# A mamba block with a mixture of experts on eight cores: another order in the prefix, wide input products, the gate's projection moved into the loop

## The chip, the cores and the metric

The kernel runs on the 8 cores of one Trainium2 chip, one program on all of them. The metric is the device time of the slowest core in microseconds; of several executions the median is taken.

## The reference

Two sequences of 2048 tokens with 128 channels. Each token is normalised, and the block adds a mamba layer and a mixture of experts, both of the normalised token, to the input:

```python
xn = layernorm(x)
u, z = split(xn @ W_in.T)                      # 256 channels each
u = silu(causal_conv4(u) + conv_b)
dt_r, B, C = split(u @ W_x.T, [8, 24])         # 8, 16 and 16 columns
dt = softplus(dt_r @ W_dt.T + b_dt)
h[t] = exp(dt[t] * A) * h[t-1] + dt[t] * u[t] * B[t]    # 16 states for each channel
y = (sum over states of h[t] * C[t] + u * D) * silu(z)
mamba = y @ W_out.T
ffn = sum over the best 2 of 8 experts of gate * (gelu(xn @ W1 + b1) @ W2 + b2)
      + gelu(xn @ Ws1 + bs1) @ Ws2 + bs2
out = x + mamba + ffn
```

## The kernel before

Each core owns 512 tokens (OWN) of one sequence and computes the state with which they begin from a window of earlier tokens: up to 112 tokens (NEAR) for the states that forget fast, up to 600 (DEEPER) for the five slowest. Channels lie on the partitions, in two halves h = 0 and 1. There is no exchange between cores.

The order of every engine is written out by hand, with semaphores between them. The program has two parts.

The prefix loads x and normalises it on VectorE (DVE), transposes it on TensorE (PE), projects it to u and z, convolves it (half 0 of OWN by PE, half 1 by DVE, half 0 of NEAR by GpSimd, called POOL, half 1 of NEAR by DVE), takes silu on ScalarE (ACT), projects to x_dbl (the rows of B, C and dt_r), and makes dt by Abs (DVE), Exp and Ln (ACT) and a sum (DVE). dtu is dt times u. B rows are needed on all partitions: for OWN, PE multiplies one-column picks with split_BC, a copy of the rows in three bf16 pieces (spread_B writes PSUM banks spread0 and spread1 in turn); for windows and for C, rows are written to DRAM and read back spread over the partitions (B_near, B_deep, C_all).

The loop has 32 steps k, two (the halves) for each of 16 states, from the one that forgets fastest to the slowest. In each step ACT makes the decay exp(A dt) into one of 12 ring slots (decay), DVE multiplies dtu with the spread B row into PSUM bank bu0 or bu1 (input_term) and scans (scan, into the ring), POOL multiplies with C (hc, 8 slots) and PE adds hc to y by a product with the identity (state_sum). At steps 0, 8, 16 and 22 DVE first scans the windows of a group of states, whose decays ACT has made (window_decays) and whose inputs POOL has made (window_inputs). Everything else is hung on the steps by the tables PE_AT, ACT_AT, PE_FIRST, DVE_AT and POOL_AT: the deep part of the prefix (convolution, x_dbl, dt), the router (route, scale, gating, gates, gatesT), the expert layers (ffn0 to ffn3 and shared, drained by the GELUs) and their gates. A step's background work comes ahead of or behind the step's own instruction on its engine. An engine works off its instructions in order, so a wait holds all that is queued behind it.

The order on DVE in the loop is product, product, scan, scan:

```python
                if k % DC == 0:
                    for h in range(DC):
                        input_term(k + h)
                if k in first_of:
                    window_scan(first_of[k])
```

For readers who follow the names: the first ring scan is the first instruction of line 1020, the input products are line 995, the window scans lines 1005 and 1010, the state sums line 1206, the deep dt line 1053, the warm-up products line 1125, conv_w's products line 1128, raw_near line 1137, POOL's taps lines 562 and 566, and x_dbl's copy by DVE lines 951 (NEAR) and 969 (OWN).

## Time and profile before

| what | us |
|---|---|
| median of three runs | 113.5 |
| lowest and highest | 113.06 and 114.15 |
| the profiled execution | 113.5 |
| its span on core 2, the slowest | 111.7 |
| spans of the eight cores | 108.6 to 111.7 |
| DVE busy in the span of core 2 | 94.4 |
| PE, ACT, POOL busy | 88.1, 72.4, 72.8 |

A span reaches from the first to the last instruction of a core. Busy time is the union of an engine's instructions; an instruction that overlaps the one before it counts once. The rows below have their times in microseconds from the start of the span of their core. In a row by stretch, each engine's busy time has the number of its instructions behind it, PEld is PE's weight load, the clock is the granted share of PE's full clock (1.00 is 2.4 GHz, 0.50 is 1.2 GHz), and the DMA columns are the mean busy share of the 16 DMA engines and GB/s.

### The profile page before, as it was taken

The numbers are of one execution on the slowest core, as the hardware profiler recorded it, in microseconds if no ns is written. First come the engines' busy times: TensorE is split into PE (matmuls) and PEld (weight loads), VectorE is DVE, ScalarE is ACT, GpSimd is POOL, SyncE is SP. The second block draws the span as 40 slices with busy tenths as digits, with TensorE's granted clock in tenths as the row PEclk, the third lists the DMA queues.
The fourth block names the chain that finished last, engine by engine and source line by source line (L and its number), as shares of the span: only waits on it lengthen the run. The fifth ranks groups of instructions, "written<-read, shape, count | busy, mean of one in ns | idle before, by whom it ended". The sixth has DMA issues, their size and how long they took to land.

```text
span 111.7 us, 1148 instructions; the slowest of 8 cores (108.6 to 111.7 us)
## 1 busy us (share of the span) xinstructions
PE 88.1 (79%) x257; PEld 39.6 (35%) x261; DVE 94.4 (84%) x150; ACT 72.4 (65%) x177; POOL 72.8 (65%) x102
## 2 busy tenths in 40 slices
PE   3999999987899849990199997855999934878860
PEld 2434443433453212340124342212438921213750
DVE  0263685875999999999999999999999999999950
ACT  0303316899999996999995789897400699990000
POOL 4070696808605989935998999999920678965500
PEclk9999589999999999999959999996569999999997
DMA  1798000003499000069993300400000000000011
GB/s 34 225 174 245 12 0 0 3 15 79 162 201 345 13 0 0 4 76 128 140 401 128 136 0 0 158 30 0 0 0 0 6 0 0 6 0 0 0 47 62
DMA packets 6071, 7.90 MB, mean 71 GB/s; under 512 B 2092, under 2 KB 3587, under 8 KB 6060
## 3 DMA queue, kind: packets, MB, share of 16 engines
q1 hardware_dynamic: 5752, 7.39, 26.0%
q10 hardware_dynamic: 308, 0.39, 1.1%
q14 instruction: 8, 0.07, 0.2%
q8 instruction: 3, 0.05, 0.2%
HBM read 7.47 MB, written 0.31 MB: 70 GB/s over the span
## 4 chain that ended last, share of the span: by engine, by line
issue 29%; POOL 23%; PE 20%; DVE 19%; ACT 4%; POOLq 0%; DVEq 0%
POOL hc L686 16%; PE bu L1125 6%; DVE bu L995 4%; DVE ring L1020 4%; PE bu L1083 4%; POOL w_input L595 3%; POOL soft L610 2%; PE y L1206 2%; DVE w_decay L1010 2%; PE bu L1142 2%; DVE dt L962 1%; DVE x_tok L874 1%; PE pre_bank L1287 1%; DVE dt L1053 1%; PE bu L1128 1%
## 5 line engine op out<-in xcount | busy, mean ns | idle before, releaser
L686 POOL TENSOR_TENSOR hc<-ring,C_all 128x512 f32<-128x512 f32 x30 | 38.9, 1313 | 10.2 <-DVE ring L1020 10.1
L1206 PE MATMUL y<-hc,early_s 128*128 128x512 f32 x60 | 35.1, 690 | 7.1 <-POOL hc L686 4.8
L1020 DVE TENSOR_TENSOR_SCAN ring<-ring,w_decay,bu 128x512 f32<-128x512 f32 x32 | 39.6, 1266 | 0.1
L763 ACT ACTIVATE ring<-dt,early_s 128x512 f32<-128x512 f32 x32 | 21.0, 710 | 1.2 <-POOL hc L686 1.2
L995 DVE TENSOR_TENSOR bu<-dtu,spread 128x512 f32<-128x512 f32 x32 | 20.3, 681 | 0.0
L1206 PEld LDWEIGHTS y<-hc,early_s 128*128 128x128 f32 x60 | 12.0, 215 | 19.9 <-POOL hc L686 13.4
L756 ACT ACTIVATE w_input<-dt,early_s 128x76 f32<-128x76 f32 (+7 forms) x32 | 12.7, 399 | 7.7 <-DVE w_decay L1010 7.7
L1098 PE MATMUL spread<-split_BC,pick 128*128 128x512 bf16 x12 | 4.9, 408 | 9.5 <-DVE bu L995 8.8
L1010 DVE TENSOR_TENSOR_SCAN w_decay<-w_decay,w_input 128x616 f32<-128x616 f32 (+2 forms) x3 | 10.3, 3425 | 0.0
L747 ACT ACTIVATE w_decay<-dt,early_s 128x56 f32<-128x56 f32 (+7 forms) x32 | 10.2, 399 | 0.0
L1098 PEld LDWEIGHTS spread<-split_BC,pick 128*128 128x128 bf16 x16 | 1.6, 104 | 19.7 <-DVE bu L995 16.8
L1125 PE MATMUL bu<-gates_c 128*88 128x352 f32 x10 | 6.2, 803 | 1.8 <-POOL one_col L544 1.8
L595 POOL TENSOR_TENSOR w_input<-w_dtu,B_deep 128x264 f32<-128x264 f32 (+4 forms) x5 | 6.9, 1381 | 0.0
L610 POOL TENSOR_TENSOR soft<-zs,C_all 128x512 f32<-128x512 f32 x2 | 2.6, 1289 | 6.0 <-DVE w_decay L1010 6.0
L866 DVE BATCH_NORM_STATS2 bn<-x_tok 128x6 f32<-128x128 f32 x9 | 2.0, 280 | 4.8 <-DMA x_tok<-x 4.8
L756 ACT ACTIVATION_READ_ACCUMULATOR w_input<-dt,early_s 128x1 f32 x32 | 6.0, 186 | 0.0
L602 POOL TENSOR_TENSOR w_input<-w_dtu,B_near 128x224 f32<-128x224 f32 (+2 forms) x6 | 5.1, 876 | 1.2 <-DMA B_near<-BC_rows 1.2
L562 POOL TENSOR_SCALAR e_rows_sb<-soft,early_s 128x112 f32<-128x112 f32 x4 | 2.6, 657 | 4.2 <-ACT soft L707 4.2
L586 POOL TENSOR_TENSOR w_dtu<-dt,u 128x224 f32<-128x224 f32 (+1 forms) x2 | 2.9, 1458 | 2.9 <-DVE dt L962 2.7
L701 ACT ACTIVATE conv_w_all<-pre_bank 128x512 f32<-128x512 f32 x1 | 0.6, 598 | 6.1 <-PE pre_bank L1128 6.1
L1083 PE MATMUL bu<-xnT,w_conv 128*128 128x512 f32 x8 | 4.3, 690 | 0.0
L1125 PEld LDWEIGHTS bu<-gates_c 128*88 128x88 f32 x10 | 2.5, 264 | 4.4 <-issue 2.5
(184 smaller groups left out, 145.7 us busy)
## 6 DMA issues: line engine op xcount, KB each, us to landing
C_all<-BC_rows SPq DMA_DIRECT2D x8, 512.0 KB, 9.1
late_s<-late SPq DMA_DIRECT2D x1, 704.0 KB
B_near<-BC_rows SPq DMA_DIRECT2D x1, 392.0 KB, 8.5
B_deep<-BC_rows SPq DMA_DIRECT2D x1, 300.0 KB, 5.7
x_tok<-x SPq DMA_DIRECT2D x1, 256.0 KB, 4.4
out<-x_tok SPq DMA_DIRECT2D x2, 128.0 KB, 2.7
B_near<-BC_rows SPq DMA_DIRECT2D x1, 224.0 KB, 5.0
early_s<-early ACTq DMA_DIRECT2D x1, 192.0 KB, 4.2
```

Source lines behind the costliest of these rows:

```text
L595: pool.tensor_tensor(both(w_input, DEEP)[:, :, at:at + WIN[s]], w_dtu[:, :, win], b.broadcast_to([P, DC, WIN[s]]), ALU.mult).then_inc(S["w ...
L686: pool.tensor_tensor(hc[:, k % HC_SLOTS, :], ring[:, k % RING, :], C_all[:, n % C_SLOTS, :], ALU.mult).then_inc(S["hc_done"], 1)
L747: ins = act.activation(window(w_decay, h, s), dt[:, h, OWN0 - WIN[s]:OWN0], ACT.Exp, scale=A[:, h * NS + s:h * NS + s + 1])
L756: act.activation(window(w_input, h, s), dt[:, h, OWN0 - WIN[s]:OWN0], ACT.Copy, scale=A[:, h * NS + s:h * NS + s + 1], accum_out=exponent[ ...
L763: act.activation(ring[:, k % RING, :], dt[:, h, OWN], ACT.Exp, scale=A[:, h * NS + s:h * NS + s + 1]).then_inc(S["dA_done"], 1)
L995: dve.tensor_tensor(bu[h][:, :], dtu[:, h, :], spread[n % 2][:, :], ALU.mult).then_inc(S["bu_done"], 1)
L1010: dve.tensor_tensor_scan(states, states, w_input[:, DC * G_AT[g]:DC * G_AT[g + 1]], 0.0, ALU.mult, ALU.add).then_inc(S["w_scanned"], 1)
L1020: dve.tensor_tensor_scan(ring[:, k % RING, :], ring[:, k % RING, :], bu[h][:, :], enters, ALU.mult, ALU.add).then_inc(S["h_done"], 1)
L1083: return pe.matmul(dst, w_conv[:, k, h * P:(h + 1) * P], xnT[:, cols.start - HALO + k:cols.stop - HALO + k], start=(k == 0), stop=(k == KC ...
L1098: pe.matmul(spread[n % 2][:, :], pick[:, n:n + 1].broadcast_to([P, P]), split_BC[:, :], start=True, stop=True).then_inc(S["spread_done"], 1)
L1125: pe.matmul(bu[0][0:GK, 0:TT * GK], gates_c[:, 0, :], gates_c[:, :, :].rearrange("p n g -> p (n g)"), start=True, stop=True)
L1206: pe.matmul(y[k % DC][:, :], ident, hc[:, k % HC_SLOTS, :], start=False, stop=False, skip_group_check=True).then_inc(S["hc_used"], 1)
```

## The change

It has several parts, all in one step:

- The warm-up on PE has 3 products instead of 5. Only the first half of conv_w is spread at the start; the second follows behind the dt products, into post_bank, and ACT copies it between the first window decays.
- The products for z and their silus leave the prefix. PE makes them at step 10 (pre_bank and post_bank), and ACT takes their silus right ahead of the GELUs, with a table load of their own; POOL and DVE wait for them only where they use zs.
- x_dbl of OWN goes to spread0 in one group, half 1 first; ACT takes the silu of half 1 of OWN before that of half 0. DVE takes the statistics of the deep tiles before its convolution of OWN.
- POOL normalises the deep tiles (before: DVE), makes the last piece of split_BC (before: DVE) and clears its window columns at the start. ACT casts expert_rows at the GELUs (before: DVE, in the prefix).
- On ACT, the split of B and C and the Exp and Ln of dt come ahead of the deep xnT copy and the window decays.
- The window inputs of group 0 are made by DVE (near_input) from B rows that PE spreads into bu1, instead of by POOL from B_near; the DMA of those rows is gone.
- Two dummy products of PE (keep_busy) stand ahead of the first spread_B.
- The products for a state's two halves are one instruction over 128x1024 (input_terms), from state 1 on; the banks bu0 and bu1 become one tensor.
- In the loop, the deep silus move from ACT step 5 to 12, the deep dt on DVE from step 9 to 11, the GELUs from step 17 to 19, the gates on DVE from steps 18, 18, 20, 21 to 20, 20, 21, 21, with the tables adapted.

The core of the diff:

```diff
-WARM_UP = 5
+WARM_UP = 3
-NEAR_ITEMS = ["raw_near", "raw", "conv0", "z0", "z1", "x_dbl_near", "dt_near", "x_dbl", "dt0", "dt1"]
+NEAR_ITEMS = ["raw_near", "raw", "conv0", "x_dbl_near", "x_dbl", "dt_near", "dt0", "dt1", "B_near"]
-PE_AT = {'x_dbl': 2, 'dt0': 4, 'dt1': 4, 'ffn0': 10, 'ffn1': 10, 'ffn2': 10, 'ffn3': 10, 'shared': 10, 'gatesT': 14, 'experts': (21, 21, 21, 21)}
-ACT_AT = {'window1': 5, 'logits': 4, 'scale': 9, 'silu': 5, 'x_dbl': 10, 'dt': 13, 'window2': 15, 'gelu': 17, 'gates': 20, 'gatesT': 21, 'window3': 17}
-PE_FIRST = {'gate0': 16, 'gate1': 16, 'gate2': 17, 'gate3': 17}
-DVE_AT = {'route': (5, 7, 8, 9, 10), 'dt': 9, 'asked': 30, 'gate': (18, 18, 20, 21)}
-POOL_AT = {'window1': 2, 'window2': 5, 'gating': 12, 'dt': 10, 'window3': (11, 13, 14, 16, 17), 'last_c': (22, 24)}
+PE_AT = {'x_dbl': 3, 'dt0': 4, 'dt1': 4, 'z0': 10, 'z1': 10, 'ffn0': 12, 'ffn1': 12, 'ffn2': 12, 'ffn3': 12, 'shared': 12, 'gatesT': 14, 'experts': (21, 21, 21, 21)}
+ACT_AT = {'window1': 5, 'logits': 2, 'scale': 13, 'silu': 12, 'x_dbl': 13, 'dt': 14, 'window2': 16, 'gelu': 19, 'gates': 20, 'gatesT': 21, 'window3': 17}
+PE_FIRST = {'gate0': 16, 'gate1': 16, 'gate2': 18, 'gate3': 18}
+DVE_AT = {'route': (4, 7, 8, 9, 10), 'dt': 11, 'asked': 30, 'gate': (20, 20, 21, 21)}
+POOL_AT = {'window1': 2, 'window2': 5, 'gating': 12, 'dt': 12, 'window3': (13, 14, 15, 16, 17), 'last_c': (22, 24)}
...
-        bu = [bank("bu%d" % c) for c in range(DC)]
+        bu_both = ctx.enter_context(nc.psum_tensor("bu", [P, DC, T], F32))
+        bu = [bu_both[:, c, :] for c in range(DC)]
...
+            def gate_silus():
+
+                act.preload_act_table_set("silu_and_others")
+                for h in range(DC):
+                    bank, filled, drained, n = place("z%d" % h)
+                    act.wait_ge(filled, n)
+                    act.activation(zs[:, h, :], bank[:, :], ACT.Silu).then_inc(drained, 1)
+
             def gelus():
+                act.wait_ge(S["late_in"], 16 * N_LATE)
+                act.activation(expert_bf[GP:GK, :], expert_rows, ACT.Copy).then_inc(S["expert_done"], 1)
+                gate_silus()
                 act.preload_act_table_set("gelu_and_others")
...
             window_decays(0, 0)
-            act.wait_ge(S["BC_rest"], 1)
-            act.activation(split_BC[MID:P, :], rest_BC[MID:P, :], ACT.Copy).then_inc(S["BC_mid"], 1)
-            for h in range(DC):
-                softplus_log(soft[:, h, :], 2 + h)
+            act.wait_ge(S["xT_done"], 4)
+            act.activation(xnT[:, 0:4 * P], bu[0][:, :], ACT.Copy).then_inc(S["deep_xnT_done"], 1)
+            act.wait_ge(S["conv_w_spread"], 2)
+            act.activation(conv_w_all[:, KCONV * P:], post_bank[:, :], ACT.Copy).then_inc(S["conv_w_copied"], 1)
+            window_decays(0, 1)
             act.wait_ge(S["dt_done"], 2)
             decay(0)
-            window_decays(0, 1)
...
+            def near_input(h):
+                w = WIN[GROUPS[0][0]]
+                dtu_w = w_dtu[:, h, OWN0 - w:OWN0].rearrange("p (a w) -> p a w", a=1)
+                dve.tensor_tensor(group_view(w_input, h, 0)[:, :, 1:], dtu_w.broadcast_to([P, len(GROUPS[0]), w]),
+                                  bu[1][:, 0:len(GROUPS[0]) * w].rearrange("p (s w) -> p s w", w=w), ALU.mult).then_inc(S["w_input_near_done"], 1)
...
+            def input_terms(n):
+
+                dve.wait_ge(S["spread_done"], n + 1)
+                dve.wait_ge(S["h_done"], DC * n)
+                over_halves = spread[n % 2][:, :].rearrange("p (o t) -> p o t", o=1).broadcast_to([P, DC, T])
+                dve.tensor_tensor(bu_both[:, :, :], dtu[:, :, :], over_halves, ALU.mult).then_inc(S["bu_done"], DC)
...
+            def keep_busy(count, at=None):
+                for n in range(count):
+                    pe.matmul((at or spread[1])[0:GK, 0:TT * GK], gates_c[:, 0, :], gates_c[:, :, :].rearrange("p n g -> p (n g)"),
+                              start=True, stop=True)
...
             for h in range(DC):
                 dt_proj((pre_bank, y[1])[h][:, :], h, OWN).then_inc(S["near_filled"], 1)
...
+            for n in range(len(GROUPS[0])):
+                w = WIN[GROUPS[0][n]]
+                ins = pe.matmul(bu[1][:, n * w:(n + 1) * w], pick_f[0:NS, n:n + 1].broadcast_to([NS, P]),
+                                x_dbl[0:NS, OWN0 - w:OWN0], start=True, stop=True)
+            ins.then_inc(S["near_filled"], 1)
+            pe.wait_ge(S["raw_copied"], 2)
+            spread_conv_w(1, post_bank)
+            pe.wait_ge(S["deep_normed"], len(DEEP_TILES))
+            pe.wait_ge(S["u_done"], DC)
+            for n, tile in enumerate(DEEP_TILES):
+                ins = pe.transpose(bu[0][:, n * P:(n + 1) * P], normed(tile), ident)
+            ins.then_inc(S["xT_done"], 1)
+            pe.wait_ge(S["x_dbl_done"], 2)
+            keep_busy(2)
+            pe.wait_ge(S["pick_cast"], 1)
+            pe.wait_ge(S["split_zeroed"], 1)
+            pe.wait_ge(S["BC_high"], 2)
+            pe.wait_ge(S["BC_split"], 1)
+            spread_B(0)
+            spread_B(1)
...
+                if item in ("z0", "z1"):
+                    bank, filled, drained, n = place(item)
+                    pe.wait_ge(drained, n - 1)
+                    pe.matmul(bank[:, :], w_z_s[:, int(item[1]) * P:(int(item[1]) + 1) * P], xnT[:, OWN], start=True, stop=True).then_inc(filled, 1)
```

## Rows read from the trace of the kernel before

**Rows 1.** Core 2: stretch, length, busy of PE, PEld, DVE, ACT, POOL, clock, DMA.

```profile
7.88:11.30 3.42, 3.15 (x14) 1.62 (x13) 1.63 (x5) 1.04 (x3) 0.14 (x1) 1.00 0.78 224
11.30:14.71 3.41, 3.41 (x7) 1.57 (x6) 2.10 (x7) 1.30 (x4) 2.50 (x4) 0.50 0.03 9
...
31.05:40.00 8.95, 7.57 (x20) 3.05 (x19) 8.95 (x13) 8.86 (x19) 5.32 (x6) 1.00 0.61 167
...
52.30:55.67 3.37, 0.24 (x2) 0.22 (x3) 3.37 (x9) 3.37 (x9) 2.76 (x3) 1.00 0.98 106
55.67:59.08 3.41, 3.41 (x6) 1.03 (x5) 3.41 (x6) 3.39 (x8) 3.35 (x4) 0.50 1.03 394
```

**Rows 2.** DVE in order of time: start, duration, line, operation (dt pair, one state).

```profile
28.07 0.69 DVE L962 SCALAR_TENSOR_TENSOR dt<-pre_bank,soft 128x512 f32<-128x512 f32 x1
28.79 0.69 DVE L984 TENSOR_TENSOR dtu<-dt,u 128x512 f32<-128x512 f32 x1
...
35.70 1.26 DVE L995 TENSOR_TENSOR bu<-dtu,spread 128x512 f32<-128x512 f32 x2
36.87 2.44 DVE L1020 TENSOR_TENSOR_SCAN ring<-ring,w_decay,bu 128x512 f32<-128x512 f32 x2
39.23 1.26 DVE L995 TENSOR_TENSOR bu<-dtu,spread 128x512 f32<-128x512 f32 x2
```

**Rows 3.** All engines in order of time, core 2, the prefix.

```profile
1.83 6.17 PE L1125 MATMUL bu<-gates_c 128*88 128x352 f32 x10 [1.83 <-POOL one_col L544]
...
10.87 0.84 PE L1137 MATMUL post_bank<-xnT,early_s 128*128 128x115 f32 x4 [0.27 <-ACT xnT L703]
...
12.21 2.58 POOL L562 TENSOR_SCALAR e_rows_sb<-soft,early_s 128x112 f32<-128x112 f32 x4 [4.19 <-ACT soft L707]
...
14.70 2.41 DVE L939 SCALAR_TENSOR_TENSOR relu<-soft,early_s,relu 128x512 f32<-128x512 f32 x3
...
16.64 0.76 POOL L566 TENSOR_TENSOR relu<-e_rows_sb 128x112 f32<-128x112 f32 x1
...
17.04 0.86 DVE L866 BATCH_NORM_STATS2 bn<-x_tok 128x6 f32<-128x128 f32 x4
...
22.57 0.74 DVE L969 TENSOR_SCALAR x_dbl<-bu,early_s 41x512 f32<-41x512 f32 x1 [0.40 <-PE bu L1092]
...
24.31 0.60 ACT L742 ACTIVATE xnT<-spread 128x512 f32<-128x512 f32 x1
...
24.90 1.03 ACT L747 ACTIVATE w_decay<-dt,early_s 128x56 f32<-128x56 f32 x4
...
31.09 1.28 DVE L995 TENSOR_TENSOR bu<-dtu,spread 128x512 f32<-128x512 f32 x2
...
33.35 2.42 DVE L1020 TENSOR_TENSOR_SCAN ring<-ring,w_decay,bu 128x512 f32<-128x512 f32 x2
```

**Rows 4.** Core 3 by stretch, as rows 1.

```profile
19.16:22.57 3.41, 3.12 (x10) 1.08 (x8) 2.54 (x8) 2.73 (x7) 0.77 (x2) 1.00 0.09 23
22.57:25.98 3.41, 3.35 (x5) 1.32 (x5) 2.11 (x5) 3.16 (x9) 3.25 (x6) 0.50 0.96 209
```

**Rows 5.** DVE by line and shape, core 2: busy, mean ns, idle before.

```profile
L962 DVE SCALAR_TENSOR_TENSOR dt<-y,soft_near 128x224 f32<-128x224 f32 x1 | 0.4, 393 | 0.0
```

**Rows 6.** DVE and ACT in order of time, core 2, deep dt to step 19.

```profile
53.51 0.66 DVE L1053 SCALAR_TENSOR_TENSOR dt<-post_bank,soft 128x488 f32<-128x488 f32 x1
...
57.70 1.27 DVE L995 TENSOR_TENSOR bu<-dtu,spread 128x512 f32<-128x512 f32 x2
...
58.60 1.28 ACT L795 ACT_TABLE_LOAD   x1
...
61.20 0.69 ACT L810 ACTIVATE hid<-post_bank,early_s 128x512 f32<-128x512 f32 x1 [1.32 <-PE post_bank L1236]
...
67.00 1.95 ACT L763 ACTIVATE ring<-dt,early_s 128x512 f32<-128x512 f32 x3
...
73.56 1.28 DVE L1020 TENSOR_TENSOR_SCAN ring<-ring,w_decay,bu 128x512 f32<-128x512 f32 x1
```

More of the change, by code:

```diff
@@ L264, in mamba_moe_kernel @@
         N_LATE, N_CONSTS = 5, 4 + 2 * (NEAR_GROUPS + DEEP_STATES)
-        W_INPUTS = [DC * (g + 1) for g in range(NEAR_GROUPS)] + [DC * NEAR_GROUPS + DEEP_STATES]
+        W_INPUTS = [0] + [DC * g for g in range(1, NEAR_GROUPS)] + [DC * (NEAR_GROUPS - 1) + DEEP_STATES]
         def place(item):
@@ L540, in _ @@
             pool.memset(gates_c[:, :, :], 0.0).then_inc(S["zeroed"], 1)
+            pool.memset(one_col[:, :], 1.0).then_inc(S["zeroed"], 1)
             pool.memset(minus_half[:, :], -0.5).then_inc(S["consts"], 1)
@@ L543, in _ @@
             pool.memset(split_BC[:, :], 0.0).then_inc(S["split_zeroed"], 1)
-            pool.memset(one_col[:, :], 1.0).then_inc(S["zeroed"], 1)
+            for buf in (w_decay, w_input):
+                for g in range(NEAR_GROUPS):
+                    w = 1 + WIN[GROUPS[g][0]]
+                    pool.memset(both(buf, g).rearrange("p h (s w) -> p h s w", w=w)[:, :, :, 0:1], 0.0).then_inc(S["consts"], 1)
+                for s in GROUPS[DEEP]:
+                    pool.memset(both(buf, DEEP)[:, :, AT[s] - G_AT[DEEP]:AT[s] - G_AT[DEEP] + 1], 0.0).then_inc(S["consts"], 1)
+            pool.memset(gates[:, :, NE:NE + 1], 1.0).then_inc(S["consts"], 1)
             def inverse_deviation(first, n, tiles):
@@ L715, in _ @@
             act.activation(u[:, 1, NEAR], convolved[:, NW:DC * NW], ACT.Silu, bias=conv_b[:, 1:2])
-            act.wait_ge(S["near_filled"], near("conv0"))
-            act.activation(u[:, 0, OWN], bu[0][:, :], ACT.Silu, bias=conv_b[:, 0:1]).then_inc(S["u_done"], 1)
             act.wait_ge(S["pool_tapped"], 2 * KCONV - 1)
@@ L918, in _ @@
             norm(range(4, 6), 1)
-            norm(range(6, TILES), 2)
             def conv_weights():
@@ L940, in convolve @@
                     ins.then_inc(S["tapped"], 1)
+            norm(range(6, TILES), 2)
             dve.wait_ge(S["xT_done"], 2)
@@ L1036, in _ @@
                     dve.wait_ge(S["consts"], N_CONSTS)
-                if k % DC == 0:
+                    dve.wait_ge(S["w_dtu_done"], 1)
+                    dve.wait_ge(S["near_filled"], near("B_near"))
                     for h in range(DC):
-                        input_term(k + h)
+                        near_input(h)
+                    dve.wait_ge(S["deep_xnT_done"], 1)
+                    dve.wait_ge(S["w_input_near_done"], DC)
+                if k == 0:
+                    for h in range(DC):
+                        input_term(h)
+                elif k % DC == 0:
+                    input_terms(k // DC)
                 if k in first_of:
@@ L1157, in _ @@
             x_dbl_proj(spread[1][0:NX, 0:NW], NEAR).then_inc(S["near_filled"], 1)
-            pe.wait_ge(S["u_done"], 1)
-            x_dbl_part(bu[0][:, :], 0, OWN, P)
+            for n, h in enumerate((1, 0)):
+                pe.wait_ge(S["u_done"], n + 1)
+                ins = pe.matmul(spread[0][:, :], w_x_s[:, h, :], u[:, h, OWN], start=(n == 0), stop=(n == DC - 1))
+            ins.then_inc(S["near_filled"], 1)
             pe.wait_ge(S["w_dt_in"], 16)
@@ L1194, in _ @@
             ins.then_inc(S["logits_filled"], 1)
+            pe.wait_ge(S["diag_done"], DC)
+            pe.matmul(y[0][:, :], diag_D[:, 0, :], u[:, 0, OWN], start=True, stop=False, skip_group_check=True)
+            pe.wait_ge(S["deep_xnT_done"], 1)
+            pe.wait_ge(S["conv_w_copied"], 1)
+            conv(post_bank[:, 0:DW], 0, DEEPER).then_inc(S["post_filled"], 1)
+            pe.wait_ge(S["consts"], N_CONSTS)
+            spread_B(2)
+            spread_B(3)
+            pe.wait_ge(S["upper_conv_w_done"], KCONV)
             conv(pre_bank[:, 0:DW], 1, DEEPER).then_inc(S["pre_filled"], 1)
             pe.wait_ge(S["late_in"], 16 * N_LATE)
-            pe.wait_ge(S["diag_done"], DC)
-            for h in range(DC):
-                if h:
-                    pe.wait_ge(S["logits_drained"], 1)
-                pe.matmul(y[h][:, :], diag_D[:, h, :], u[:, h, OWN], start=True, stop=False, skip_group_check=True)
+            pe.wait_ge(S["logits_drained"], 1)
+            pe.matmul(y[1][:, :], diag_D[:, 1, :], u[:, 1, OWN], start=True, stop=False, skip_group_check=True)
             def state_sum(k):
@@ L1256, in _ @@
                 if k % DC == 0:
-                    for n in range(2, AHEAD) if k == 0 else ():
-                        spread_B(n)
-                    if k // DC + AHEAD < NS:
+                    if 0 < k // DC < NS - AHEAD:
                         spread_B(k // DC + AHEAD)
```

124 lines of the change are left out of this document (45 added, 79 removed).

## Prediction

> **What bounds the kernel now.** I read the spans of the cores first (in the table above): core 2 is the slowest, its span is 111.7 us, the profiled execution's time is 113.5 us, and the 1.8 us between them stay as they are. 113.5 us is also the median of the three runs, so every sum below is made on it. A difference under about 1% (1.1 us) can't be told from no change here.
>
> The busy time by stretch comes next [rows 1]: from 31.05 us VectorE (DVE) is busy 8.95 of 8.95 us, and so it goes on to about 102 us. The loop is a chain of DVE instructions, so the kernel's time is three things: the moment of the first ring scan (S0, 33.35 us), the DVE work after it, and whatever makes DVE wait. One state takes 3.53 us (35.70 to 39.23) [rows 2]: two input products, two scans.
>
> What sets S0 is read in the order of time [rows 3], with the granted clock beside it [rows 1]. TensorE (PE) was granted 0.50, its 1.2 GHz level, from 11.30 to 14.71 us, just under its first long product and the convolution; in the stretch before, it had one-row products (conv_w) and 128-column transposes. On core 3 the same fall comes later, at 22.57 us, behind nine-row dt products and transposes [rows 4].
>
> **The prefix.** Take after's steps on core 2.
>
> Start: the ten warm-up passes last 6.17 us at the 1.2 GHz level, about 0.59 each [rows 3]; six of them, begun about 0.5 us sooner because one_col is now cleared second, end near 4.8 us. With one conv_w product less, the transposes wait for the norms of DVE alone. I put raw_near (10.87 before) at 9.35 us, 1.5 us earlier.
>
> POOL's taps start with the copy behind raw_near. They take 5.2 us (12.21 us to the end of the last at 17.40) and now end at 15.95. ScalarE (ACT), PE and DVE make x_dbl near from that by about 17.2. DVE's own convolution takes 2.9 us (0.49 us and the three taps of 2.41, [rows 3]) and now stands behind the deep statistics (1.2 us, from 17.04 to the 18.2 at which their sums end). It runs from 13.4 to 16.3 us. Two silus of 0.6 to 0.7 us, in the new order, end at 17.7; the second half of x_dbl on PE ends at 19.0. So DVE copies x_dbl out at 19.1 us instead of 22.57: 3.5 us gained. The z products, z silus, the dt_near product between the halves of x_dbl, the deep norms and the cast of expert_rows are what went from this path. The deep norms go to POOL: four instructions of about 0.66 us (as POOL's tap products) behind its taps, done near 20 to 21 us; nobody needs them before PE's deep transposes at about 23.
>
> From that copy to the first input product (P0, 31.09 us) it is 8.5 us now. The copy of xnT (0.60) and four window decays (1.03) [rows 3] stood on ACT ahead of the two Exp and Ln and now stand behind them: 1.6 us less. Two near_input products of 224 columns come in, at some 0.3 us each (393 ns [rows 5] less the overlap): 0.6 us more. By DVE and ACT alone P0 starts at 19.1 + 8.5 - 1.6 + 0.6 = 26.6 us. POOL's new link in BC_split (up to 1.3 us, as its other products of 512 columns) ends near 24.3 us; the B_near DMA is no longer awaited, and C_all goes out sooner on SP's queue. These cost nothing here.
>
> PE is the unknown. Behind dt1 (21.8 us) it has, in order, eight passes for B_near, conv_w's second half, four transposes, four **dummy** passes of 352 columns and the first spread_B; P0 waits for that. At 2.4 GHz they sum to 0.8 + 0.9 + 0.4 + 1.2 + 0.4 = 3.7 us, hidden (25.7 us). At 1.2 GHz, the level of the warm-up row, to 7.4 us: P0 at 29.2. From about 19 us PE has nine-, sixteen- and one-row products and transposes, which is what it had before both falls of the clock [rows 1, 4]. I take the clock to fall during this queue on the slowest core, nearer to the upper end: P0 at 28.3. From P0 to S0 it is 2.26 us as before [rows 3]. **S0: 30.6 us**, bounds 28.9 and 31.5; gain 2.75 us (1.85 to 4.45).
>
> **Products of 128x1024.** Inside the loop no DVE instruction waits for the one just before it: P0 and P1 wait for scans two back, the scans for products two back. So the pair of products takes 1.17 us (35.70 to 36.87), 0.585 each, though one lasts 0.68: they overlap by 0.09. Where one does wait for its neighbour (dt 28.07, dtu 28.79) the distance is 0.72 for 0.69: 0.03 more than the duration [rows 2]. A wait on the neighbour costs 0.12 us. The wide product must wait for both scans (S1 is its neighbour), and S0 for it: two such waits per state. The instruction saved gives back what a start costs: 512 columns at 1.04 ns (0.393 us for 224 columns, 0.69 for 512, [rows 2, 5]) are 0.53 of the 0.585 us, so 0.05. Some waits fall on other work: behind route parts at steps 7 and 9, dt at 11, gates at 21 and before the window scans at 8, 16, 22. States 1 to 5 keep seven waits: 7 x 0.12 - 5 x 0.05 = +0.59 us. States 10 to 14 keep eight: +0.71. At state 15 DVE waited 0.2 us for PE's y anyway, so nothing is added. If such waits were free, the same places give -0.25 and -0.25; that is the lower bound.
>
> The rule that speaks here is that of the Trainium skill, "VectorE: DVE Perf Modes", section "The DRAIN you can't avoid": the next DVE instruction doesn't start until the pipe is empty, and a semaphore on each costs nothing extra, so one should cut instructions. By it the fifteen merges would be a pure gain. The rows above, with 0.585 us from start to start for 0.68 us of duration, don't agree.
>
> **ACT and the moved steps.** The z silus, expert_rows' copy and a third table load now stand in front of the GELUs, which move from step 17 to 19; the deep dt moves from DVE step 9 to 11. ACT's deep window decays wait for that dt. Before, from its end (54.17) to the GELU table load it is 4.43 us (58.60), from the first GELU (61.20) to the next decay 5.8 (67.00) [rows 6]. After, from the dt's end D: 4.43, two decays 1.22, the copy 0.6 (as the xnT copy), load 1.28, two silus 1.1, load 1.28, GELUs and load 5.8, decay 0.71: scan 19 can't start before **D + 16.4 us**. DVE alone would need, from state 6's products (57.70) to scan 19 (73.56), 15.86 less the two gates that leave (2 x 0.585): 14.7 us [rows 6], 15.2 with its new waits. So DVE stalls 1.2 us, and this stretch costs 16.42 - 14.69 = +1.73 us, whatever the products do there. Gates at 20 and 21 are the same four instructions; their products on PE are ready about 1 us ahead. POOL's chain from D (dt product 2.3 us, then its window products and hc's, 17.5 in all) is done some 7 us before the deep window scan needs it. The route's second part waits for ACT's scale at step 13; ACT is there about 1 us earlier.
>
> **Sum.** 113.5 - 2.75 + 0.59 + 1.73 + 0.71 = **113.8 us**. Over its bounds for S0 this case goes from 112.1 to 114.7.
>
> **Rivals.** (a) PE's clock stays up in the pause, since the dummies fill it. Then S0 is 28.9 us and the time 113.5 - 4.45 + 3.03 = 112.1. For it: the dummies use all 128 rows, and neither fall had such work ahead of it. Against it: they come behind the weak products, and on core 3 the deep transposes among these didn't help [rows 4]. (b) Waits on a neighbour cost nothing: 113.5 - 2.75 - 0.25 + 1.73 - 0.25 = 112.0, and with (a) 110.3. The 0.585 us against 0.72 speak against it [rows 2]. (c) Slower: between states 4 and 6 PE stands twice for some 2.6 us, because spread_B waits in its queue for DVE's products. Before, a pause there (busy 0.24 of 3.37 us) was followed by 0.50 until 59.08 [rows 1]. After, the z products and three state sums, 5 x 0.86 us, lie there, from D + 1.2. At 1.2 GHz they end at D + 9.8, while the first FFN product is wanted at D + 8.1, when z0 is drained: the GELUs and scan 19 come 1.7 us later, 115.5 us. It decides from the point where FFN0 starts after z0's drain. Against it: each pause here is half as long. (d) The prefix gains nothing, because x_dbl waits for POOL's taps or for a cold convolution; 116.5. POOL's taps depend on raw_near alone, which only the norms hold back, so I give it little.
>
> **Chances.** Forecast case 0.44, (a) 0.20, (b) 0.13, (a) with (b) 0.05, (c) 0.14, (d) 0.04. The range that leaves out 2 in 10 is 111.4 to 115.3 us. Faster by over 1% (under 112.4): (b), (a) with (b), most of (a), a little of the forecast: 0.34. Slower by over 1% (above 114.6): (c), (d), the forecast's upper end: 0.24. Within 1%: 0.42.
>
> **What would show it.** In the new profile: x_dbl's copy on DVE near 19.1 us; first wide product near 28 with PE's spread_B as its releaser (or near 26.6 with ACT or DVE's own work: (a)); S0 near 30.6 on the slowest core; wide products of about 1.2 us; a state of 3.73 us instead of 3.53, with DVE idle 0.03 rather than overlapped (3.48 under (b)); scan 19 released by ACT's decay about 1 us late, 16.4 us behind the deep dt; PE at 0.50 under the z products only in (c). The forecast is wrong if S0 is outside 28.9 to 31.5, if a state is under 3.6 us, or if DVE doesn't wait at scan 19.

## The result: 1.3% slower, and the profile after

The changed kernel took 115.35 us in the median of 18 runs (114.5 to 117.2), the kernel before 113.5 (113.06 to 114.24). Over the fast runs alone (in the others the cores 0 to 3 or 4 to 7 were granted a lower clock and took longer) the ratio is 1.013, with a 95% interval of 1.0106 to 1.0154, so about 115.0 us against my 113.8. The profiled execution took 114.81 us; its slowest core is core 6 with a span of 113.0 us, against 111.7 us on core 2 before. Cut at the same ring scans, the two spans differ as follows (starts of the scans, in us):

| stretch | before, core 2 | after, core 6 | difference |
|---|---|---|---|
| start to S0 | 33.35 | 29.03 | -4.32 |
| S0 to S12 | 25.53 | 26.67 | +1.14 |
| S12 to S19 (two gates fewer after) | 14.68 | 15.34 | +0.66 |
| S19 to S22 (two gates more after) | 14.03 | 15.08 | +1.05 |
| S22 to S31 | 16.93 | 18.25 | +1.32 |
| S31 to the end | 7.19 | 8.65 | +1.46 |

The prefix gave more than I had put down, and every stretch behind it gave some back.

**Prefix.** VectorE of core 6 in order of time (start, duration, line, operation), beside [rows 3]:

```profile
18.90 0.74 DVE L974 TENSOR_SCALAR x_dbl<-spread,early_s 41x512 f32<-41x512 f32 x1 [1.75 <-PE spread L1184]
...
25.99 0.68 DVE L994 TENSOR_TENSOR w_input<-w_dtu,bu 128x224 f32<-128x224 f32 x2
26.76 1.29 DVE L1003 TENSOR_TENSOR bu<-dtu,spread 128x512 f32<-128x512 f32 x2
...
29.03 2.43 DVE L1035 TENSOR_TENSOR_SCAN ring<-ring,w_decay,bu 128x512 f32<-128x512 f32 x2
```

and TensorE of the same core, then its clock by stretch (columns as in [rows 1]):

```profile
21.66 0.66 PE L1204 MATMUL bu<-early_s,x_tok 128*128 128x128 f32 x4
22.15 1.35 PE L1151 MATMUL spread<-gates_c 128*88 128x352 f32 x4
23.81 0.38 PE L1124 MATMUL spread<-split_BC,pick 128*128 128x512 bf16 x1 [0.32 <-POOL split_BC L647]
```

```profile
20.40:23.80 3.40, 3.10 (x17) 1.59 (x17) 2.71 (x6) 3.26 (x7) 3.08 (x7) 1.00 0.28 101
23.80:27.20 3.40, 2.17 (x11) 1.38 (x11) 3.28 (x6) 3.38 (x12) 1.26 (x4) 1.00 0.84 120
27.20:30.60 3.40, 3.40 (x6) 1.39 (x5) 3.40 (x6) 3.37 (x8) 1.07 (x4) 0.50 0.99 128
...
52.30:55.70 3.40, 0.59 (x3) 0.08 (x2) 3.27 (x5) 1.18 (x4) 3.40 (x3) 1.00 1.03 173
102.30:105.70 3.40, 3.40 (x13) 2.33 (x12) 3.37 (x6) 0.00 (x0) 1.41 (x2) 0.50 0.01 2
```

Read the first product (L1003) first: 26.76 us, with no idle time in front of it, straight behind near_input. TensorE's first spread_B began at 23.81, three us earlier, so TensorE doesn't set it. Its clock stays at 1.00, the 2.4 GHz level, until 27.2. On core 3 the granted clock was 0.50 from 22.1 to 25.5 us, under this same queue. There the product still starts straight behind near_input, 1.1 us after both spread_B have ended (TensorE, then VectorE, of core 3):

```profile
22.52 2.55 PE L1151 MATMUL spread<-gates_c 128*88 128x352 f32 x4
24.86 0.95 PE L1124 MATMUL spread<-split_BC,pick 128*128 128x512 bf16 x2
```

```profile
26.94 1.29 DVE L1003 TENSOR_TENSOR bu<-dtu,spread 128x512 f32<-128x512 f32 x2
```

S0 lies between 28.5 and 29.2 us on all eight cores (before: 30.6 to 33.4).

**Loop.** VectorE, one state, then the deep dt and scan 19; beside [rows 2, 6]:

```profile
31.59 1.23 DVE L1010 TENSOR_TENSOR bu<-dtu,spread 128x1024 f32<-128x1024 f32 x1
32.95 2.45 DVE L1035 TENSOR_TENSOR_SCAN ring<-ring,w_decay,bu 128x512 f32<-128x512 f32 x2
35.54 1.23 DVE L1010 TENSOR_TENSOR bu<-dtu,spread 128x1024 f32<-128x1024 f32 x1
...
53.77 0.66 DVE L1079 SCALAR_TENSOR_TENSOR dt<-post_bank,soft 128x488 f32<-128x488 f32 x1
...
71.04 1.28 DVE L1035 TENSOR_TENSOR_SCAN ring<-ring,w_decay,bu 128x512 f32<-128x512 f32 x1 [0.66 <-ACT ring L763]
```

A state takes 35.54 - 31.59 = 3.95 us (3.53 before, 3.73 predicted). From the product's end (32.82) to the scan it is 0.13 us, and from the second scan's end to the next product 0.13 to 0.14. Such gaps count as VectorE's idle time in the view by line (busy, mean ns, idle before): 3.7 us in all, of which 0.7 are the wait for ScalarE.

```profile
L1035 DVE TENSOR_TENSOR_SCAN ring<-ring,w_decay,bu 128x512 f32<-128x512 f32 x32 | 39.7, 1266 | 2.2 <-ACT ring L763 0.7
L1010 DVE TENSOR_TENSOR bu<-dtu,spread 128x1024 f32<-128x1024 f32 x15 | 18.4, 1226 | 1.5
```

From S19 to S22 the difference of 1.05 us is three things: two gates more (2 x 0.585 = 1.17), the gaps of the wide products (some 0.35), and a window scan at step 22 that takes 0.50 less. GpSimd's hc ran 1.0 us into that scan before (until 81.63) and 0.5 us after (79.69 to 80.16); the last section has what that does. GpSimd and VectorE before, core 2, then VectorE after, core 6:

```profile
75.45 6.18 POOL L686 TENSOR_TENSOR hc<-ring,C_all 128x512 f32<-128x512 f32 x5
...
80.66 6.89 DVE L1010 TENSOR_TENSOR_SCAN w_decay<-w_decay,w_input 128x2834 f32<-128x2834 f32 x1
```

```profile
79.69 6.39 DVE L1025 TENSOR_TENSOR_SCAN w_decay<-w_decay,w_input 128x2834 f32<-128x2834 f32 x1
```

**ScalarE** behind the deep dt, which ends at 54.43:

```profile
54.52 4.32 ACT L747 ACTIVATE w_decay<-dt,early_s 128x132 f32<-128x132 f32 x10 [2.44 <-DVE dt L1079]
...
70.23 0.72 ACT L763 ACTIVATE ring<-dt,early_s 128x512 f32<-128x512 f32 x1
```

Scan 19 comes at 71.04, 16.6 us behind the dt (predicted 16.4). It is the one place in the loop where VectorE waits for another engine on this core.

### The profile page after: what moved, and what is told of

The parts are those of the page before. It is cut to its first block, busy times and chain, and to the rows that moved or that the text cites. A ratio compares the mean times of both kernels' runs of the same rounds, so it can differ in the third digit from the quotient of the medians.

```text
span 113.0 us, 1152 instructions; the slowest of 8 cores (111.5 to 113.0 us)
## 1 busy us (share of the span) xinstructions
PE 88.6 (78%) x265; PEld 41.1 (36%) x269; DVE 93.3 (83%) x131; ACT 73.8 (65%) x179; POOL 74.5 (66%) x105
## 4 chain that ended last, share of the span: by engine, by line
POOL 25%; issue 20%; ACT 19%; DVE 18%; PE 9%; DMA 4%; SPq 0%; POOLq 0%; DVEq 0%
POOL hc L689 18%; ACT ring L763 7%; DVE ring L1035 4%; DMA x_tok<-x 4%; ACT w_decay L747 3%; POOL w_input L596 3%; DVE relu L948 3%; DVE bu L1010 3%; POOL soft L612 2%; PE spread L1184 2%; PE y L1236 1%; PE pre_bank L1308 1%; DVE bn L877 1%; DVE w_decay L1025 1%; PE post_bank L1308 1%
## 5 line engine op out<-in xcount | busy, mean ns | idle before, releaser
L1236 PE MATMUL y<-hc,early_s 128*128 128x512 f32 x60 | 32.9, 658 | 6.1 <-POOL hc L689 5.8
L1010 DVE TENSOR_TENSOR bu<-dtu,spread 128x1024 f32<-128x1024 f32 x15 | 18.4, 1226 | 1.5
L1025 DVE TENSOR_TENSOR_SCAN w_decay<-w_decay,w_input 128x616 f32<-128x616 f32 (+2 forms) x3 | 9.6, 3202 | 0.0
L1109 PE MATMUL post_bank<-xnT,w_conv 128*128 128x488 f32 x8 | 5.1, 801 | 0.0
L1151 PE MATMUL bu<-gates_c 128*88 128x352 f32 x6 | 3.8, 810 | 1.3 <-POOL one_col L541 1.3
L1270 PE MATMUL post_bank<-xnT,late_s 128*128 128x512 f32 x4 | 2.3, 644 | 2.4 <-ACT zs L800 1.9
L948 DVE SCALAR_TENSOR_TENSOR relu<-soft,early_s,relu 128x112 f32<-128x112 f32 (+1 forms) x6 | 3.5, 577 | 0.2
L1109 PE MATMUL pre_bank<-xnT,w_conv 128*128 128x488 f32 x8 | 3.4, 572 | 0.0
```

The lines of the kernel that those rows point to most:

```text
L948: ins = dve.scalar_tensor_tensor(to, raw[:, src + k:src + k + width], tap, to, ALU.mult, ALU.add)
L1010: dve.tensor_tensor(bu_both[:, :, :], dtu[:, :, :], over_halves, ALU.mult).then_inc(S["bu_done"], DC)
L1025: dve.tensor_tensor_scan(states, states, w_input[:, DC * G_AT[g]:DC * G_AT[g + 1]], 0.0, ALU.mult, ALU.add).then_inc(S["w_scanned"], 1)
L1109: return pe.matmul(dst, w_conv[:, k, h * P:(h + 1) * P], xnT[:, cols.start - HALO + k:cols.stop - HALO + k], start=(k == 0), stop=(k == KC ...
L1236: pe.matmul(y[k % DC][:, :], ident, hc[:, k % HC_SLOTS, :], start=False, stop=False, skip_group_check=True).then_inc(S["hc_used"], 1)
```

## Experiments

All are timed against the kernel before in the same session; the ratios are to it. "Halves" means two products of 128x512 per state again. The medians are of all runs of a kernel; the times in the text are the ratio times the median of the kernel before in the same session (113.4 to 113.8 us).

| run | what | ratio (95% interval) | median us |
|---|---|---|---|
| e1_narrow | after, halves | 0.996 (0.993 to 0.998) | 113.03 |
| e2_wide_only | before, wide products | 1.040 (1.036 to 1.045) | 117.81 |
| e3_no_dummies | after, no dummy products | 1.013 (1.008 to 1.017) | 114.97 |
| e4_single_wait | after, foreign waits moved | 1.003 (1.000 to 1.005) | 114.01 |
| e5_rows_later | after, C_all fetched earlier | 1.010 (1.007 to 1.014) | 114.35 |
| e6_narrow_rows | e1 with e5 | 0.987 (0.982 to 0.992) | 112.33 |
| e7_narrow_tuned | e6, dt at 10, window decays at 13 | 0.996 (0.994 to 0.999) | 113.02 |
| e8_single_inc1 | e4, semaphore raised by one | 1.003 (1.000 to 1.006) | 114.41 |
| e9_dt10_cast | e6, dt at 10, cast at 13 | 0.990 (0.985 to 0.994) | 112.24 |
| e10_before_rows | before, C_all fetched earlier | 1.000 (0.997 to 1.002) | 113.41 |
| e11_gates_first | e9, gates 2 and 3 a step earlier on TensorE | 0.982 (0.977 to 0.987) | 111.81 |
| e12_gates_inputs | e11, last window product later on GpSimd | 0.984 (0.979 to 0.989) | 112.03 |

### e1_narrow: the products in halves

```
                 elif k % DC == 0:
-                    input_terms(k // DC)
+                    for h in range(DC):
+                        input_term(k + h)
```

> The changed kernel with the input products of states 1 to 15 in halves of 512 columns again; prefix, dummies, z products and steps as in the change. Theory (the wide product is what takes the prefix's lead back, through waits on the neighbour): a state takes 3.54 us again instead of 3.95, S0 stays at 29.0 us; states 1 to 5 end 2.0 us sooner, the deep dt ends near 52.4 us, scan 19 comes 16.6 us behind it (69.0), the last scan near 101.1, the whole 110.1 to 110.7 us. Rival (waits on a neighbour are free, and the merge saves instructions): the state is no shorter, and the time is the changed kernel's 115.0 or up to 0.8 us more. Rival (the lead is lost on ScalarE and in the tail, not in the products): scan 19 stays near 71 us, time 114 to 115.

Measured: 0.996, so 1.7% or 2.0 us less than the changed kernel. The state is 3.54 us again. But the time, 113.0 us, is over 2 us above the upper end of the expectation. On cores 0 to 3, S12 comes at 53.6 to 54.7 us (after: 55.5 to 55.9), S19 at 69.2 to 70.2, and S22 anywhere from 83.6 to 86.3. The largest wait of VectorE on core 1 (waited, times, longest) is ScalarE's:

```profile
DVE ring L1038 <- ACT ring L763: 2.0, 1, 2.0
```

So the wide products cost about 2 us here and are not the whole loss. What spreads S22 is looked for in e5 and e6.

### e2_wide_only: the wide products alone

```
-        bu = [bank("bu%d" % c) for c in range(DC)]
+        bu_both = ctx.enter_context(nc.psum_tensor("bu", [P, DC, T], F32))
+        bu = [bu_both[:, c, :] for c in range(DC)]
...
+                elif k % DC == 0:
+                    input_terms(k // DC)
```

> The kernel before with the products of 128x1024 alone. Theory: S0 stays at 33.0 to 33.4 us, a state takes 3.95 instead of 3.54 us; from S0 to the last scan it is 71.2 us in the kernel before and 75.3 in the changed one, of which 0.7 were a wait for ScalarE, so 3.5 to 4.2 us more: 117.0 to 117.7 us. My prediction's sizes (two waits of 0.12 us per state) would give 113.5 + 1.3 to 2.5 = 114.8 to 116.0. Rival (waits are free): 112.5 to 113.5 us.

Measured: 1.040, 4.5 us more (4.0 between the profiled executions, 117.46 and 113.5 us), so at or a little above the upper end of the theory. S0 is where it was (32.88 on core 2), and VectorE's state is

```profile
35.45 1.23 DVE L1005 TENSOR_TENSOR bu<-dtu,spread 128x1024 f32<-128x1024 f32 x1
36.80 2.45 DVE L1028 TENSOR_TENSOR_SCAN ring<-ring,w_decay,bu 128x512 f32<-128x512 f32 x2
39.39 1.23 DVE L1005 TENSOR_TENSOR bu<-dtu,spread 128x1024 f32<-128x1024 f32 x1
```

3.94 us. My sizes and the rule of free waits both fall: where VectorE waits for nothing else, the wide products cost 4.5 us, not 1.3 to 2.5 and not less than nothing.

### e4_single_wait and e8_single_inc1: where the 0.41 us of a state lie

e4 moves the waits on TensorE and ScalarE ahead of the second scan of the state before; e8 besides raises the product's semaphore by one instead of two.

```
+                if h == 1 and ready.get(k // DC + 1):
+                    foreign_waits(k // DC + 1)   # spread_done, dA_done of the next state
```

```
-                dve.tensor_tensor(bu_both[:, :, :], dtu[:, :, :], over_halves, ALU.mult).then_inc(S["bu_done"], DC)
+                dve.tensor_tensor(bu_both[:, :, :], dtu[:, :, :], over_halves, ALU.mult).then_inc(S["bu_done"], 1)
```

> The changed kernel with the wide products kept, but the waits on other engines (spread_done, dA_done) of a state moved ahead of the second scan of the state before, where nothing waits for the neighbour; the wide product then waits for the scans alone, and the first scan for the product alone. States 9 and 10 keep the old order, since ScalarE's decay is late there. Theory (a wait that stands as an instruction of its own between two neighbours costs about 0.1 us on top of the 0.12 that a single wait on the neighbour costs): a state takes 3.73 to 3.75 instead of 3.95 us, 11 or 12 states: 2 us less, some of it lost to the wait for scan 19, time 113.0 to 113.8 us. Rival (the 0.22 us are the wait on the neighbour itself, however many waits there are): the state stays at 3.95, time 115.0.

> The changed kernel with the foreign waits moved to the second scan of the state before, as in the run before, and the wide product raising its semaphore by one instead of by two (all waits on it counted anew). In the run before the first scan started 0.04 us behind the product's end, but the product still started 0.10 us behind the scan, its one wait standing as an instruction of its own. Theory (the product's step of two leaves no room for a wait on the instruction; with a step of one it is carried): the product starts 0.04 us behind the scan, a state takes 3.73 to 3.76 us instead of 3.82, the time falls by 0.5 to 1 us against the run before. Rival (the shape of the operands, or something else, leaves no room): a state stays at 3.82 us, time 114.0 us.

VectorE of core 0 in e4, then in e8:

```profile
91.81 1.23 DVE L1017 TENSOR_TENSOR bu<-dtu,spread 128x1024 f32<-128x1024 f32 x1
93.08 2.45 DVE L1047 TENSOR_TENSOR_SCAN ring<-ring,w_decay,bu 128x512 f32<-128x512 f32 x2
95.63 1.23 DVE L1017 TENSOR_TENSOR bu<-dtu,spread 128x1024 f32<-128x1024 f32 x1
```

```profile
91.45 1.23 DVE L1017 TENSOR_TENSOR bu<-dtu,spread 128x1024 f32<-128x1024 f32 x1
92.72 2.45 DVE L1047 TENSOR_TENSOR_SCAN ring<-ring,w_decay,bu 128x512 f32<-128x512 f32 x2
95.20 1.23 DVE L1017 TENSOR_TENSOR bu<-dtu,spread 128x1024 f32<-128x1024 f32 x1
```

The state is 3.82 us in e4 and 3.75 us in e8, with the same instructions of the same length as after's 3.95. In the changed kernel's trace a semaphore instruction of 0.05 us stands between the product's end and the scan, and another between the scan and the product: where an instruction has several waits, two of them are taken by one ahead of it. In e4 the scan's one wait rides on the scan and the gap is 0.04 us; the product's wait still stands alone (0.02 us long, gap 0.10), and with a step of one it rides too. So e4's expectation (3.73 to 3.75) missed by one of its two waits, and e8's was met. The times: e4 as expected (1.003, 113.7 us); e8 no less than e4, against the expectation. Behind S22, where nothing else waits, e8 has 17.66 us to S31 on core 0 against e4's 17.89, and from S0 to S12 26.24 against 26.32, so only 0.3 us were there to gain; before scan 19 ScalarE's chain takes any gain (VectorE waited 0.9 us there in e4).

The Trainium skill, "Perfetto Trace Analysis", section "Identifying Dependency Chains", says that instructions that wait on several engines may get semaphore instructions put ahead of them. The trace agrees for two waits; in e4 one wait was enough, ahead of the product that raises its semaphore by two.

### e3_no_dummies: the clock in the prefix

```
-            keep_busy(2)
```

> The changed kernel without the two dummy products in TensorE's pause before the first spread_B. Theory (the first input product is set by the chain of ScalarE and VectorE, TensorE's spread_B is done some 2 us before it): S0 stays at 28.9 to 29.2 us and the time within 0.5 us of the changed kernel's, whatever the clock does; if the dummies held the clock, the granted 0.50 now begins near 22 to 24 us instead of 27. Rival (my forecast's step: in this queue the clock falls and TensorE decides): S0 at 30 to 31 us, time 1 to 1.6 us above the changed kernel's.

Measured: 1.013, as the changed kernel. S0 on the eight cores is 28.2 to 29.3 us. Core 1, TensorE and VectorE, and the stretches (columns as in [rows 1]):

```profile
23.26 1.01 PE L1124 MATMUL spread<-split_BC,pick 128*128 128x512 bf16 x2 [1.28 <-POOL split_BC L647]
```

```profile
26.41 1.29 DVE L1003 TENSOR_TENSOR bu<-dtu,spread 128x512 f32<-128x512 f32 x2
```

```profile
20.40:23.80 3.40, 2.12 (x12) 0.72 (x9) 2.77 (x5) 3.29 (x7) 3.17 (x5) 0.81 0.47 150
23.80:27.20 3.40, 2.61 (x11) 2.14 (x10) 3.27 (x7) 3.38 (x12) 1.25 (x4) 0.50 0.80 117
```

Without the dummies the clock falls to 0.50 at 21.4 to 24.1 us on all eight cores; with them, in the changed kernel's trace, at 22.1 on one core and at 26.1 to 27.2 on six. The dummies don't hold it reliably, though: nine of the runs below and above (e1, e4 to e9, e11, e12) have them and the same prefix, and in their traces it falls between 20.8 and 22.5 us on 33 of 72 cores. Held or not, it makes no difference: over these and the changed kernel S0 is 27.9 to 29.5 us on the cores with such a fall and 28.1 to 29.5 on those without (medians 28.9 and 28.9). In e3 both spread_B are done at 24.3 us, two us ahead of the product, but without dummies in the queue. With them the lead can be used up: on core 6 of e8 the first spread_B ends at 26.75 us, as the product begins, the latest of all.

### e5_rows_later, e6_narrow_rows, e10_before_rows: SyncE's queue

```
-DEEP_ROWS_AT = 4
+DEEP_ROWS_AT = 5
```

> The changed kernel, wide products kept, with one thing moved on SyncE's queue: the fourth pair of C_all rows is fetched ahead of the deep rows of B instead of behind them. Theory (part of the prefix's lead is lost on that queue: the fetch is issued only when the deep x_dbl is drained, at 44 to 48 us as before, so GpSimd's hc of step 12 waits 1.2 to 1.9 us, TensorE's state sums and the gate products behind them come late): GpSimd's wait before hc of step 12 is gone, from scan 19 to scan 22 it is 14.7 us on every core instead of 14.7 to 16.1, and the time is 114.0 to 114.7 us. Rival (the wide products alone decide, GpSimd's delay is hidden): no change, 115.0 us.

> Products in halves again, and the fourth pair of C_all fetched ahead of the deep rows. Theory (with the products in halves VectorE runs into GpSimd's late hc sooner, and its gate of step 21 waits up to 3.2 us for TensorE): scan 22 comes at 83.5 to 85 us on every core, where it lay between 83.6 and 87.4 without the move; the time is 111.0 to 111.8 us. Rival (that wait is TensorE's clock, which was at 0.50 there, and not the queue): scan 22 stays spread as it was, 113.0 us.

> The kernel before with the fourth pair of C_all fetched ahead of the deep rows alone. There GpSimd waited 1.1 us before hc of step 12, and VectorE waited for nothing but 0.2 us near the end. Theory (the queue costs time only once the loop runs earlier, so that the gate products behind hc become due): no change, 113.4 us. Rival (an earlier fetch is worth the same everywhere): 0.5 us less, as on the changed kernel.

SyncE and GpSimd of core 6 in the changed kernel (the first C_all of the last SyncE row is the fourth pair):

```profile
45.26 2.24 SPq L527 DMA_DIRECT2D B_deep<-BC_rows  x5
47.53 21.50 SPq L517 DMA_DIRECT2D C_all<-BC_rows  x5
...
58.08 1.27 POOL L689 TENSOR_TENSOR hc<-ring,C_all 128x512 f32<-128x512 f32 x1 [1.22 <-issue]
```

and in e5:

```profile
21.95 2.46 SPq L517 DMA_DIRECT2D C_all<-BC_rows  x3
...
56.72 1.28 POOL L689 TENSOR_TENSOR hc<-ring,C_all 128x512 f32<-128x512 f32 x1 [0.19 <-DVE ring L1035]
```

The fetch went out at 47.53 us, behind deep rows that wait for the deep x_dbl, and GpSimd's hc of step 12 waited with no releaser in the profile ("issue"); the fetch landed at 57.96. With the fetch at 22 to 24 us the wait is gone, and from S19 to S22 it is 14.7 us on all cores (after: 14.7 to 15.9, and the longer the wait for the fetch, the longer: 0.3 us and 14.73 on core 2, 1.2 and 15.08 on core 6, 1.9 and 15.88 on core 0). e5 gains 0.3% (114.6 us, as expected, but its interval overlaps after's, so the gain isn't clear of the noise), e6 0.9% over e1, and on the kernel before it gains nothing. There the expectation of e10 had a false premise: hc of step 12 starts at 60.23 us on core 2, 0.07 behind its scan, and the rows had landed at 57.44, so it didn't wait for them at all. e6's S22 is 84.1 to 84.7 us on all eight cores, as expected, and its time (0.987, 112.0 us) 0.2 us above the expectation. So the queue is a cost of the shift: the loop starts 4.3 us sooner, the deep rows only 1.1 us (44.98 to 43.87 us), and what stands behind them is late.

### e7_narrow_tuned, e9_dt10_cast: ScalarE ahead of scan 19

```
-DVE_AT = {'route': (4, 7, 8, 9, 10), 'dt': 11, ...
+DVE_AT = {'route': (4, 7, 8, 9, 10), 'dt': 10, ...
```

Both have this; e7 besides 'window2' at 13 instead of 16 on ScalarE, e9 the cast of expert_rows at its step 13.

> As the kernel with halves and the earlier fetch, and besides the deep dt on VectorE at step 10 instead of 11 and ScalarE's decays of the second window at its step 13, where it waits for the deep x_dbl, instead of 16. Theory (scan 19 is set by ScalarE's chain of 16.6 us behind the deep dt, which begins too late): the wait of 2.0 us before scan 19 falls to 0.5 or less, the time is 109.5 to 110.5 us. Rival (the chain is held by TensorE's deep x_dbl, at a fixed time): scan 19 stays where it was and the time is that of the run without this, 111.0 to 111.8 us.

> As the kernel with halves and the earlier fetch of C_all (112.3 us), and besides the deep dt on VectorE at step 10 instead of 11 and the cast of expert_rows on ScalarE moved from ahead of the z silus to its step 13, where ScalarE waits 1.1 us for the deep x_dbl. Theory (scan 19 is set by ScalarE's chain behind the deep dt; the chain is 0.63 us shorter, and ScalarE no longer idles 1.65 us ahead of it): VectorE's wait of 1.0 us before scan 19 is gone, the time is 111.0 to 111.5 us. Rival (the gain comes back as a wait for GpSimd or TensorE at the gates, as in the run with ScalarE's window decays moved): 112.0 to 113.0 us.

Both expectations failed. Of e7's waits of VectorE on core 1 this one is new:

```profile
DVE route_sb L901 <- ACT route_sb L853: 1.1, 1, 1.1
```

The decays that I had put at ScalarE's step 13 stand there ahead of the route's scale, and VectorE's route waits 1.1 us for that. The gate of step 21 waits another 1.2 us for TensorE there, and the wait before scan 19 is still 0.8. In e9 the wait before scan 19 falls to 0.2 us on core 1 (S19 at 68.14 instead of 69.85), and it comes back as the rival said. GpSimd, TensorE and VectorE of that core:

```profile
61.48 1.61 POOL L632 CAST split<-route_sb 128x32 bf16<-128x32 f32 x1
...
70.24 2.76 POOL L596 TENSOR_TENSOR w_input<-w_dtu,B_deep 128x1200 f32<-128x1200 f32 x1
72.92 6.19 POOL L689 TENSOR_TENSOR hc<-ring,C_all 128x512 f32<-128x512 f32 x5
```

```profile
74.27 2.08 PE L1239 MATMUL y<-hc,early_s 128*128 128x512 f32 x2 [2.15 <-POOL hc L689]
...
76.71 0.60 PE L1289 MATMUL post_bank<-gates_bf,expert_bf 24*128 24x512 bf16 x1
```

```profile
61.53 1.56 DVE L1027 TENSOR_TENSOR_SCAN w_decay<-w_decay,w_input 128x678 f32<-128x678 f32 x1
...
77.35 0.69 DVE L1043 TENSOR_TENSOR hid<-hid,post_bank 128x512 f32<-128x512 f32 x1 [3.20 <-PE post_bank L1289]
```

The gate waits 3.2 us for TensorE, which stands at the state sum of step 17, which waits for GpSimd's hc behind a product of 2.76 us.

### e11_gates_first, e12_gates_inputs: the gates past the late state sum

```
-PE_FIRST = {'gate0': 16, 'gate1': 16, 'gate2': 18, 'gate3': 18}
+PE_FIRST = {'gate0': 16, 'gate1': 16, 'gate2': 17, 'gate3': 17}
```

e12 has GpSimd's last 'window3' product at 18 instead of 17 as well.

> As the run before last (halves, earlier fetch of C_all, deep dt at step 10, cast at step 13; 112.2 us), with the products of gates 2 and 3 one step earlier in TensorE's queue, ahead of the state sum of step 17. Theory (VectorE's gate of step 21 waited 2.6 to 3.2 us for them, since they stood behind a state sum whose hc GpSimd gave late): that wait is gone or under 0.5 us, scan 22 comes at 82 to 83 us on every core, the time is 109.5 to 110.3 us. Rival (GpSimd's late hc only moves the wait to the next that needs TensorE or GpSimd): 111.5 to 112.3 us.

> As the run beside it, with GpSimd's last product of the deep window (128x1200, 2.7 us) at its step 18 instead of 17, so that hc of step 17 comes 2.7 us sooner. Theory (GpSimd's queue is what makes the state sums late): the same 109.5 to 110.3 us, or 0.1 to 0.3 us less where a wait at the gates was left; the window scan of step 22 doesn't wait for the product. Rival: the deep window scan waits for it, up to 1 us more.

e11, VectorE of core 0:

```profile
74.19 0.67 DVE L1043 TENSOR_TENSOR hid<-hid,post_bank 128x512 f32<-128x512 f32 x1
...
82.76 2.45 DVE L1037 TENSOR_TENSOR_SCAN ring<-ring,w_decay,bu 128x512 f32<-128x512 f32 x2
...
98.45 0.69 DVE L1051 TENSOR_TENSOR ygT<-y,zs 128x512 f32<-128x512 f32 x1 [1.44 <-PE y L1239]
```

The gate waits for nothing now, and S22 is at 82.8, 83.7 and 82.9 us on cores 0, 1 and 4, about as the theory said. But there a wait of 1.4, 0.9 and 1.4 us for TensorE's y appears at the end, and on core 5 scan 19 waited 1.4 us for ScalarE (S22 84.6). Cores 2, 3, 6 and 7 say little about the theory: their granted clock was 0.50 for long stretches from 36 us on (means of 0.79 to 0.85), and scan 19 waited 1.9 to 2.7 us for ScalarE (S22 85.0 to 86.1). The time, 0.982 or 111.8 us, is the rival's: part of the wait moved on. The ratio is the lowest of all, 1.8% below the kernel before (0.977 to 0.987), but it overlaps with those of e6, e9 and e12 (0.984), so no order among these four is shown.

## Why the prediction came out as it did

**Prefix to x_dbl and the first product: right.** x_dbl's copy at 18.90 us (19.1 predicted), P0 by VectorE's and ScalarE's own work at 26.76 (26.6).

**"I take the clock to fall during this queue on the slowest core ... P0 at 28.3": failed.** S0 was 29.03, not 30.6. On the slowest core the clock stayed up, as rival (a) had it, but the clock is beside the point: on core 3, where it did fall at 22.1 us, and on all cores of e3, S0 is the same. The step that failed is that TensorE's queue sets P0. I had laid it end to end from dt1, which ended at 21.87 us on core 3 (21.8 predicted). B_near and conv_w's second half, put behind it at 1.7 us (3.4 at the lower level), lie beside the dt products in the trace and are through at 21.9. What is left, from the transposes to the first spread_B, took 3.65 us there for my 4.0 at the lower level, and the product had 1.4 us to spare. The prices of the dummies held: a pass of 352 columns took 0.34 us at a granted 1.00 (core 6) and 0.64 at 0.50 (core 3). By that measure the warm-up passes before, 0.62 us each, were at the lower level.

**Wide products: the mechanism right, the term mis-sized.** "A wait on the neighbour costs 0.12 us" holds for a wait that rides on its instruction, as that of the dt pair from which it was taken [rows 2] and those in e8 (3.75 us, where I had 3.73). In the changed kernel both waits of a state stand as instructions ahead, and each costs 0.13 + 0.09 (the lost overlap) = 0.22: 2 x 0.22 - 0.05 = 0.39, measured 0.42. So the +0.59 and +0.71 are about half of what they should be; S0 to S12 came out at +1.14, S22 to S31 at +1.32. Alone on the kernel before the wide products cost 4.5 us (e2), on the changed one 2.0 (e1), since waits for ScalarE, GpSimd and TensorE take the place of part of them.

**The rule that speaks against me** (the Trainium skill, "VectorE: DVE Perf Modes", section "The DRAIN you can't avoid", by which a semaphore costs nothing extra, measured on a chain of copies) does not hold for this kernel: e8 and the changed kernel differ in nothing but how the waits stand and the step of one semaphore, and a state takes 3.75 us in the one and 3.95 in the other. Rival (b) falls with it. The same section adds that a next instruction that is not held starts earlier; the -0.09 us of the rows agree with that, so my sentence that they speak against the section went too far.

**ScalarE's chain: right.** D + 16.6 us for D + 16.4. S12 to S19 cost 0.66 + 1.17 (the two gates that left) = 1.83 for my 1.73. VectorE's wait was 0.66 us rather than 1.2, since its own states had become longer.

**SyncE's queue: a step left out.** The deep x_dbl is one of the steps that were moved (ScalarE's step 10 to 13), and a fetch of C_all stands behind its rows. I had named that queue for B_near and the early part of C_all and called it free. e6 prices it at 0.9%, e5 at 0.3%, within the noise; where the loop starts later (e10) the rows land in time, and it costs nothing.

**Rival (c) fell**: TensorE's clock on core 6 was 1.00 from 30.6 to 88.6 us, over the z products and the FFN. On cores 3 and 7 it was 0.50 from 56.3 and 55.3 us, under the z products, as (c) had it; the first FFN product still waited there, 0.5 and 0.7 us for ScalarE's silu of z0, and S12 to S19 took 15.34 and 15.27 us, no more than elsewhere. Rival (d) fell too.

**The end: not foreseen.** On core 6 the clock was 0.50 from 102.3 us; VectorE's copy of x_tok waits 1.1 us for TensorE there, 0.7 more than before (0.4); so it does on core 4, at 0.50 from 101.9 us, and on the other six it waits 0.4. The other 0.75 us lie behind VectorE's last instruction: the store takes until 113.0, 4.1 us, for 3.3 before; on cores 0 to 2, where VectorE's end looks as before, it takes 3.6 to 4.0, on core 4 only 2.5. That the cores, now within 1.5 us of each other, store at the same time is a guess that no run tested.

The sum came nearer than its terms deserve: 1.6 us too little for the prefix stands against some 1.2 us for the waits and 1.5 us for the end. That these nearly cancel is luck.

## What to carry to other kernels

Merging two instructions has to be weighed against what the merged one waits for. Here the two products waited for nothing that had just ended and the wide one does, on both sides: 0.42 us more per state, and still 0.22 with the waits at their cheapest (e8). Before merging, count the waits of each instruction that follows its neighbour, and which of them can't ride on the instruction; then move waits on other engines to a place where the neighbour isn't waited for, and raise the semaphore by one. When a prefix becomes shorter, look at everything that the shift brings forward to its consumer but not to its producer: transfers behind a late step in one queue, products behind a late sum in another.
